# A new order of steps in the first-layer periods of a two-stage cross-attention kernel

### Which function is being tuned?

```python
def _L0(ctx, x):                       # alignment
    attn = softmax(einsum('bsd,btd->bst', x, ctx))
    ti = einsum('bst,btd->bsd', attn, ctx)
    return tanh(concat([x, ti], -1) @ trans_W + trans_b) + x

def _mha_layer(q, k, v, ...):
    Q, K, V = relu(q @ Wq + bq), relu(k @ Wk + bk), relu(v @ Wv + bv)
    scores = Qh @ Kh.T / sqrt(64)
    scores = where(sign(abs(sum(k, -1))) == 0, NEG, scores)     # key mask
    attn = softmax(scores) * sign(abs(sum(q, -1)))              # query mask
    return layer_norm(attn @ Vh + q, gamma, beta)

for i in range(3):
    enc = _mha_layer(q, k, v, ...)
    enc = leaky_relu(enc @ Wff[i] + bff[i], 0.2) + enc
    q, k, v = enc, enc, enc
```

### What was edited?

In periods whose attended unit is in the first layer (second to fourth of a round), the natural-layout transposes go ahead of the second score group, the values' eviction ahead of the first exponentials, the second group's maxima ahead of the centring, and the natural layout's eviction right behind the second exponentials. In every period the mask's row follows the keys directly; in a period that closes an alignment, its turn and the eviction of that turn follow, ahead of the evictions of queries, keys and row; the wait for the turned probabilities comes after them. The split of an opening context comes behind the evictions of the row, and an opening alignment's scores and softmax ahead of the feed-forward. In the fourth period the alignment's add goes behind `encode`. VectorE's part of `natural_out` is renamed `keep`. No instruction is added or left out.

```diff
                 step("scores_0", attend)
+                step("values_0", attend)
                 if attend is not None and attend.l == 0:
+                    step("natural", project)
+                    step("scores_1", attend)
                     step("spread", feed)
                     step("maxes_0", attend)
+                    step("values_out", attend)
+                    step("exps_0", attend)
+                    step("maxes_1", attend)
+                    step("center", feed)
+                    step("exps_1", attend)
+                    step("natural_out", project)
                 else:
...
                 step("align_rest", closing)
-                step("natural_out", project)
-                step("norm_out", feed)
-                step("values_out", attend)
+                step("keep", project)
+                if attend is not None and attend.l > 0:
+                    step("values_out", attend)
                 step("turn_0", attend)
...
                 step("norm_parts", feed)
-                step("align_split", opening)
-                step("queries_out", project)
                 step("keys", project)
+                step("row", project)
                 if closing is not None:
                     step("normed", feed)
+                step("align_turn", closing)
+                step("align_turn_out", closing)
+                step("queries_out", project)
+                step("keys_out", project)
+                step("row_out", project)
+                step("align_split", opening)
+                if closing is not None:
                     step("turned", attend)
-                step("align_turn", closing)
-                step("keys_out", project)
-                step("align_turn_out", closing)
                 step("align_out", closing)
-                step("row", project)
-                step("row_out", project)
-                step("align_add", closing)
+                if k < 3:
+                    step("align_add", closing)
                 step("align_turned", closing)
+                step("align_scores", opening)
+                step("align_probs", opening)
                 step("feed", feed)
                 step("feed_out", feed)
-                step("align_scores", opening)
                 step("leak", feed)
-                step("align_probs", opening)
                 step("encode", feed)
+                if k == 3:
+                    step("align_add", closing)
                 step("mix", attend)
```

More of the change, by code:

```diff
@@ L273, in period @@
                     step("spread", feed)
[L274 to L281, removed]
+                    step("scores_1", attend)
+                    step("exps_0", attend)
+                    step("values_1", attend)
                     step("maxes_1", attend)
                     step("center", feed)
-                step("exps_1", attend)
-                step("natural", project)
+                    step("exps_1", attend)
+                    step("natural", project)
+                    step("natural_out", project)
                 step("align_taken", opened_at(k - 1))
@@ L288, in period @@
                 step("norm", feed)
+                step("norm_out", feed)
                 step("align_rest", closing)
-                step("natural_out", project)
-                step("norm_out", feed)
-                step("values_out", attend)
+                step("keep", project)
+                if attend is not None and attend.l > 0:
+                    step("values_out", attend)
                 step("turn_0", attend)
@@ L832, in align_rest, with keep @@
                                   ALU.mult).then_inc(al_p_rd, 1)
-            def natural_out(u):
+            def keep(u):
                 dve.wait_ge(nat_rd, u.n + 1)
@@ L920, in leak @@
                     dve.scalar_tensor_tensor(ff[:, m, :], ff[:, m, :], LEAK, ff[:, m, :], ALU.mult, ALU.max).then_inc(ffl_rd, 1)
-            steps = dict(align_split=align_split, align_probs=align_probs, align_rest=align_rest, natural_out=natural_out, row_out=row_out,
+            steps = dict(align_split=align_split, align_probs=align_probs, align_rest=align_rest, keep=keep, row_out=row_out,
                          mix=mix, spread=spread, center=center, norm_parts=norm_parts, leak=leak)
```

### What did one profiled run look like?

The page is one execution under the profiler, slowest core; times in us unless marked ns, Lnnn a source line. Parts: engine busy times, 40 slices in busy tenths (PEclk is TensorE's granted clock), DMA queues, the critical chain, the costliest instruction groups (busy, mean ns, idle before and its releaser), DMA issues.

```text
span 3125.8 us, 72947 instructions
## 1 busy us (share of the span) xinstructions
PE 2889.9 (92%) x23552; PEld 2635.0 (84%) x23552; DVE 2209.6 (71%) x8029; ACT 1923.0 (62%) x5889; POOL 1089.3 (35%) x1540
## 2 busy tenths in 40 slices
PE   5999999999999999999999999999999999999985
PEld 4888898988888888988888898988888888989884
DVE  4767676767777676767777676767677776767763
ACT  3666565666666666666666665656666665656652
POOL 2333333333333333333333333333333333333321
PEclk9999999999999999999999999999999999999986
DMA  2000000000000000000000000000000000000000
GB/s 79 7 28 1 28 5 24 14 15 22 7 23 7 28 5 24 8 21 14 15 22 7 28 1 28 5 24 14 15 23 7 28 1 28 5 24 13 6 11 4
DMA packets 62461, 52.39 MB, mean 17 GB/s; under 512 B 20450, under 2 KB 62114, under 8 KB 62116
## 3 DMA queue, kind: packets, MB, share of 16 engines
q1 hardware_dynamic: 62116, 47.69, 5.1%
HBM read 30.89 MB, written 16.78 MB: 15 GB/s over the span
## 4 chain that ended last, share of the span: by engine, by line
PE 65%; ACT 11%; issue 8%; DVE 8%; POOL 7%; DMA 0%; DVEq 0%; SPq 0%; POOLq 0%; ACTq 0%
PE ps L582 12%; PE ps L400 11%; PE ps L402 9%; PE ps L401 9%; PE ps L547 8%; PE ps L566 7%; POOL xt_lo L740 2%; PE ps L472 2%; PE ps L592 2%; DVE ff L920 2%; ACT ln_t L710 2%; PE ps L484 2%; POOL std L762 1%; ACT ff L717 1%; ACT kt_raw L675 1%
## 5 line engine op out<-in xcount | busy, mean ns | idle before, releaser
L697 ACT ACTIVATE prob<-ps,nmax 128x256 f32<-128x256 f32 (+1 forms) x1536 | 527.0, 427 | 612.6 <-DVE nmax L853 612.6
L853 DVE TENSOR_REDUCE nmax<-ps 128x2 f32<-128x512 f32 (+1 forms) x768 | 398.0, 560 | 12.9 <-PE ps L547 12.4
L566 PE MATMUL ps<-ident,prob 128*128 128x128 f32 (+1 forms) x2560 | 315.7, 275 | 9.8 <-ACT prob L697 1.9
L843 DVE TENSOR_SCALAR none_keep<-any_keep 128x1 f32<-128x1 f32 x192 | 29.6, 154 | 403.5 <-ACT keep_row L682 403.5
L566 PEld LDWEIGHTS ps<-ident,prob 128*128 128x128 f32 (+1 forms) x2560 | 283.7, 142 | 25.3 <-ACT prob L697 24.9
L762 POOL TENSOR_TENSOR std<-var,half 128x2 f32<-128x2 f32 x192 | 134.7, 701 | 402.7 <-DVE var L867 398.9
L400 PE MATMUL ps<-ln_hi,w_hi 128*128 128x256 f32 x768 | 237.0, 309 | 18.8 <-DVE ln_lo L915 18.8
L859 DVE COPY prob_t<-ps 128x512 f32<-128x512 f32 (+1 forms) x384 | 224.9, 598 | 36.4 <-PE ps L566 28.8
L758 POOL TENSOR_TENSOR kt_a<-kt_raw,keep_row 128x77 f32<-128x77 f32 (+1 forms) x132 | 76.8, 603 | 494.3 <-ACT keep_row L682 485.2
L758 POOL TENSOR_TENSOR kt_c<-kt_raw,keep_row 128x256 f32<-128x256 f32 (+1 forms) x126 | 73.2, 602 | 475.0 <-ACT keep_row L682 475.0
L758 POOL TENSOR_TENSOR kt_b<-kt_raw,keep_row 128x256 f32<-128x256 f32 (+1 forms) x126 | 73.1, 602 | 472.2 <-ACT keep_row L682 472.2
(11 more groups left out here) (246 smaller groups left out, 9159.3 us busy)
## 6 DMA issues: line engine op xcount, KB each, us to landing
out_t<-final SPq DMA_DIRECT2D x64, 256.0 KB, 2.2
xt_a<-in_x_t SPq DMA_DIRECT2D x22, 256.0 KB
xt_b<-in_x_t SPq DMA_DIRECT2D x21, 256.0 KB
xt_c<-in_x_t SPq DMA_DIRECT2D x21, 256.0 KB
prob_t<-in_w_qkvf SPq DMA_DIRECT2D x6, 512.0 KB, 4.2
ct_a<-in_ctx_t SPq DMA_DIRECT2D x22, 77.0 KB
cn_a<-in_ctx_n SPq DMA_DIRECT2D x22, 77.0 KB
ct_b<-in_ctx_t SPq DMA_DIRECT2D x21, 77.0 KB
```

Of the source, the lines that this page charges most:

```text
L566: mm = pe.transpose(bank2(j)[0:n, b, s * P:(s + 1) * P], prob[:, s, j, t:t + n], ident[:])
L697: act.activation(prob[:, s, j, 0:n], bank2(2 * s + j // 2)[:, j % 2, 0:n], ACT.Exp, bias=nmax[:, s, j:j + 1]).then_inc(p_rd, 1)
L853: dve.tensor_reduce(nmax[:, s, 2 * pair:2 * pair + 2], bank2(2 * s + pair)[:, :, 0:n], AX.X, ALU.max, negate=True).then_inc(max_rd, 1)
```

### How long did it take before?

| what | before |
|---|---|
| time, median of 3 runs | 3128.28 us |
| profiled execution: time, span | 3127.64 us, 3125.8 us |
| TensorE busy | 2889.9 us, 92% |
| VectorE busy | 2209.6 us, 71% |
| ScalarE busy | 1923.0 us, 62% |
| GpSimd busy | 1089.3 us, 35% |
| TensorE's granted clock, mean | 0.987 |
| share of TensorE in the chain that ended last | 65% |

### What happened to the run time?

The kernel now needs 0.85% more time.

The changed kernel takes 3155.36 us (median of 4 runs, 3150.32 to 3158.55) against 3128.8 us before: the ratio is 1.0085, with a 95% interval of 1.0067 to 1.0102. It is slower by 0.85%. In the changed kernel's file the lines stand about 11 further down: the score groups are L558, the residual L897, the split's last step L827, the leak L931.

A forecast was written before the change was run, and what follows sets the result against it. TensorE was taken to bound the kernel where the change acts. Savings of 2.7, 0.3 and 0.3 us against 2.7 lost gave about 0.6 us less a round, 12 us in 21 rounds: 3116 us, range 3080 to 3156.

The forecast's parts named there:

- the loss in the opening period: Opening period: the split behind the key mask's evictions makes the mix start near 1468.4 instead of 1465.73, 2.7 us lost.
- The fourth period of a round: Second score group to follow the one before by about 14.6 us instead of 17.25, 2.7 us less.
- The second and third: Second and third periods: new waits and VectorE's exposed tail eat nearly all the gain, leaving 0.3 us less each.
- the wait for the turned alignment weights: TensorE's wait before the alignment's last product, 43.0 us in all, should end because turn and eviction run earlier.
- One part of the fourth period: Leak in the fourth period: GpSimd's add no longer runs beside it; it took 1.69 us against 1.01 one period earlier.
- The strongest way to the other side: Two middle periods: ScalarE reaches the mask's eviction 1 us later, they lose what they gain; about 3155 us.
- my 1.2: Second and third periods: TensorE's wait for the split context, put at about 1.2 us.

### Why was the prediction wrong?

I forecast 3116 us, 0.4% less than before, and the kernel takes 3155 us, 0.85% more. The time lies at the edge of the stated range (3080 to 3156), but the direction was wrong.

The main cause: the opening alignment's scores now stand ahead of the feed-forward on TensorE, while the split of the context that they need has moved behind the evictions of the key mask's row on VectorE. TensorE therefore waits 3.14 us in the opening period, the first of a round of nine, and 1.29 us in each of the next two, in some 20 rounds, and after the long wait it runs at half clock for some us. With the split alone put back ahead of those evictions the kernel took 3013.62 us, 141.7 us less than the changed kernel.

The step of the prediction that failed was the loss in the opening period, where the mix was to start 2.7 us later. It starts 3.7 us later in one round and 5.1 in the next (7.54 and 8.93 us after the key mask's row, against 3.83 before). The reckoning behind the 2.7 was sound as far as it went: split done 0.8 us after the evictions, then scores, feed-forward and mix, at the durations of the kernel before. It left TensorE idle for 3.2 us in its own sum (from the end of the row, 1462.1, to the scores at 1465.3) and put the effect of that on the granted clock at nothing, without a reason. But these durations do not hold behind this wait. The granted clock falls from 1.00 to 0.50 (1.2 of 2.4 GHz), and a feed-forward matmul starts 0.21 us after the one before instead of 0.12.

With the wait kept at its length, but TensorE busy in it with 21 matmuls whose output nothing reads, the mix starts 2.6 us later (6.41 us after the row), near the 2.7 that I had summed. The clock stayed at 1.00, and the kernel took 3121.88 us, 6.4 us below the kernel before. So the missing term is the clock, 33.5 us in all (3155.36 less 3121.88), and it is what turned a small gain into a loss.

The Trainium skill, in "TensorE: Matmul & The Clock Gate", Part 1 on the clock gate, lists two states of TensorE's clock, an idle one at half rate, 1.2 GHz, and a busy one at full rate, 2.4 GHz. This trace agrees: 1.00 in the stretch of 4 us before a wait, 0.50 in the one in which TensorE resumed.

The other terms held. The fourth period of a round was to become 2.7 us shorter and became 2.90 shorter (17.25 to 14.35, between the starts of second score groups). About 0.4 us of that is no gain: transposes moved from this distance into the one from the first period to the second, which the sum, ending its loss at the start of the mix, did not count. The second and third were to become 0.3 us shorter each and became 0.46 and 0.07 shorter, so their sum held better than each of them. There its parts are visible: the wait for the turned alignment weights (43.0 us in all) ended, and waits of 1.29 us for the split, 0.70 for the residual and about 0.5 for the centred rows took its place.

One part of the fourth period came out shorter than the row that I set it against: the leak, 1.69 us there and 1.01 in the period before, went to 0.76. In the kernel before GpSimd's add of the alignment ran from 1517.36 to 1518.95 beside the leak of 1517.54 to 1519.23; in the changed kernel `encode`'s add starts when the leak's first half is done. The 1.01 us of the period before was thus itself disturbed, by an add that ran from 1499.29 to 1500.71. The Trainium skill, in "SBUF — State Buffer", section "SBUF: two separate sides", says that a VectorE operation with two SBUF inputs and a GpSimd operation that reads SBUF contend for a shared pair of ports. The leak's 0.76 and 1.69 us agree that they disturb each other; no run here shows by which rule.

The strongest way to the other side that I named, ScalarE reaching the row's eviction a microsecond later in the second and third periods, did not happen: the waits there were 1.29 us against my 1.2. I had given about 3155 us for it; that the measured 3155.36 meets this figure is chance, since the time was lost in the opening period and to the clock.

What stays open: after the same wait of 3.14 us the lowered clock cost about 2.4 us in eight of the 19 full rounds, where the first matmul behind the wait was slow already, about 1.5 us in ten, where the fall came later, and nothing in one. Why it fell at different moments is not settled here.

### What carries over to other kernels?

When a step moves ahead in one engine's list, look at what it waits for in the other engines' lists as well: here the consumer went ahead and its producer went back in the same change, and either move alone, beside the rest, made the kernel over 3.6% faster (3013.62 and 3006.38 us against 3128). A wait that a reordering puts on TensorE can cost more than its length: here the clock held behind waits of 0.9 and 1.28 us, and a wait of 3.14 us cost 1.7 us beside its length, as a mean over 20 rounds. Look at the granted clock of the stretch behind it, since the durations that the sum uses were taken at full clock. A cheap way to part the two costs is to fill the wait with work that nobody needs.

### What did the runs show of the hardware?

- A single wait of 3.14 us in a stretch where TensorE was otherwise busy was followed by half clock in 18 of the 19 full rounds; waits of 1.28 us (with the split put back) and 0.9 us (with the scores put back) at the same place were not: the granted clock in stretches of 4 us around them read 1.00.
- The fall does not come at a fixed moment. In one round the alignment's scores behind the wait still ran at full pitch and the feed-forward was slow from 1479.67 on, 1.55 us after TensorE had resumed; in the next the first matmul behind the wait, at 1620.93, was slow already, and full pitch came back only after 1626.3.
- TensorE's extra 21 matmuls a round made the kernel faster by 33.5 us, though nothing reads what they compute.
